# Sums of squares as products with a block of ones in the feed-forward stage, a cross stage in another order, and an unrolled feed-forward loop

## What was changed

In the cross stage the sums of squares of pairs 2 to 15 are gone; those of pairs 0 and 1, which the first feed-forward tile needs, are made once, in the middle of the stage. Query block 1's shift by its maximum moves from a TensorE product to VectorE, the banks of keys and queries are shared otherwise, some copies change engine, and all lists are in another order, with three pairs a step in place of four. In the feed-forward stage GpSimd squares `y` and splits the square in two, TensorE multiplies both parts by a 128x128 block of ones so that each row gets the sum over its half, and VectorE guards and inverts the full 128x512 norms in eight parts a tile. The three loops on the chip are written out. The second copy of the normalised rows (`keep`) is gone.

```diff
-        vector_shifts, tensor_shifts = [0, 2], [1, 3]
-        k_set, q_set = (1, 0, 1, 0), (0, 1, 1, 0)
+        vector_shifts, tensor_shifts = [0, 1, 2], [3]
+        k_set, q_set = (0, 1, 1, 1), (0, 0, 0, 1)
...
             # cross stage, gpsimd
-                def squares(i):
-                    pool.wait_ge(y_ready, i + 1)
...
                 for step in steps:
                     if live(old):
+                        divide(old, 0)
                         divide(old, 1)
                     if live(mid):
                         low_x(mid)
                     if live(old):
+                        divide(old, 2)
                         divide(old, 3)
+                    if live(new) and new > 0:
+                        low_c(new)
+                    if step == 5:
+                        first_rows_squares()
             # cross stage, tensor: the new list of a step
                 for step in steps:
                     new, mid, old = step, step - 1, step - 2
                     if live(old):
                         transpose_k(old, 3)
                         k_turn[old] = turns[0]
                     if live(mid):
                         project_k(mid, 0)
                     if live(old):
                         shift_q(old, 3)
                         transpose_q(old, 0)
                         keys_ctx(old)
                     if live(mid):
                         project_k(mid, 1)
                     if live(old):
                         transpose_q(old, 1)
+                    if step == 7:
+                        first_rows_sums()
                     if live(mid):
                         project_q(mid, 0)
+                        transpose_k(mid, 0)
+                        project_k(mid, 2)
+                        transpose_k(mid, 1)
+                        project_q(mid, 1)
                     if live(old):
+                        transpose_q(old, 2)
+                        mix(old)
                         transpose_q(old, 3)
                         q_turn[old] = turns[0]
                     if live(mid):
-                        project_q(mid, 1)
-                    if live(done) and done < last:
-                        sum_squares(done)
+                        project_k(mid, 3)
+                        project_q(mid, 2)
+                        transpose_k(mid, 2)
+                    if live(old) and old < last:
+                        output(old)
                     if live(mid):
+                        project_q(mid, 3)
...
             # cross stage: copies that change engine
             # scalar gains copy_k(mid, 0, 0), copy_k(mid, 2, 1), copy_g(old), copy_q(old, 0, 1)
             # vector gains shift_q(mid, 1), copy_q(old, 1, 1), copy_q(old, 2, 1)
...
             # feed-forward, gpsimd
+                def square_of(t, p):
+                    y = cross_y[:, 2 * t + p, :]
+                    pool.tensor_tensor(square[:, p, :], y, y, ALU.mult).then_inc(squared, 1)
+                def round_square(t, p):
+                    pool.tensor_copy(square_hi[:, p, :], square[:, p, :]).then_inc(square_hi_ready, 1)
+                def low_square(t, p):
+                    pool.tensor_tensor(square_lo[:, p, :], square[:, p, :], square_hi[:, p, :].bitcast(F32),
+                                       ALU.subtract).then_inc(square_ready, 1)
+                for p in range(2):
+                    square_of(1, p)
+                    round_square(1, p)
+                    low_square(1, p)
+                for t in range(NT):
                     for f in range(FC):
                         low(t, f)
+                        if t < last - 1 and f < 6:
+                            (square_of, round_square, low_square)[f % 3](t + 2, f // 3)
             # feed-forward, scalar
+                def norm_roots(t):
+                    act.wait_ge(guarded, norm_count(t, 1))
+                    act.activation(inv[:, :, :], inv[:, :, :], ACT.Sqrt).then_inc(norm_ready, 1)
             # feed-forward, vector
+                def invert(t, eighth):
+                    dve.wait_ge(norm_ready, t)
+                    part = inv[:, eighth // 4, P * (eighth % 4):P * (eighth % 4) + P]
+                    dve.reciprocal(part, part).then_inc(inv_ready, 1)
             # feed-forward, tensor
-                def spread_norms(t, p):
...
-                        ins = pe.transpose(norm_bank[:, P * n:P * n + P],
-                                           inv_wide[:, p, n, :, :].rearrange("p b c -> p (b c)"), ident[:, :])
+                def sums(t, p):
+                    pe.wait_ge(square_ready, norm_count(t, p))
+                    if t > 1:
+                        pe.wait_ge(guarded, norm_count(t - 1, p))
+                    pe.matmul(norm_bank(p), ones_r[:, :], square_hi[:, p, :], start=True, stop=False)
+                    pe.matmul(norm_bank(p), ones_r[:, :], square_lo[:, p, :], start=False, stop=True)\
+                      .then_inc(sums_done, 1)
...
                     for f in range(FC):
                         gate_up(t, f)
-                        if not last and f in (1, 3):
-                            spread_norms(t + 1, f // 2)
+                        if t == 0 and f == 0:
+                            pe.wait_ge(ones_ready, 4)
+                            for p in range(2):
+                                sums(1, p)
+                        if t < last - 1 and f in sums_at(t):
+                            sums(t + 2, sums_at(t).index(f))
```

More of the change, by code:

```diff
@@ L641, in _, with cross_phase @@
                 project(t, 1)
-def cross_phase(nc, ident, identb, x1, stats, cross, ctx_d, ctxT_d, out_y, sumsq, ffn_weights, ffn_w_in, g_d,
+def cross_phase(nc, ident, identb, x1, stats, cross, ctx_d, ctxT_d, out_y, ffn_weights, ffn_w_in, g_d,
                 g_scaled, xT_hi, xT_lo):
@@ L732, in cross_phase @@
         last = PAIRS - 1
-        steps = range(PAIRS + 3)
+        steps = range(PAIRS + 2)
         with nc.Block() as block:
@@ L797, in divide, with first_rows_squares @@
                     pool.wait_ge(q_ready, count(i, n, 1))
-                def squares(i):
-                    pool.wait_ge(y_ready, i + 1)
[L801 to L804, removed]
+                def first_rows_squares():
+                    pool.wait_ge(y_ready, 2)
+                    for p in range(2):
+                        pool.tensor_tensor(square[:, p, :], out_y[:, p, :], out_y[:, p, :], ALU.mult)\
+                            .then_inc(sq_ready, 1)
+                    pool.wait_ge(sq_ready, 2)
                 for step in steps:
-                    new, mid, old, done = step, step - 1, step - 2, step - 3
-                    if live(mid) and mid > 0:
-                        low_c(mid)
+                    new, mid, old = step, step - 1, step - 2
                     if live(old):
+                        divide(old, 0)
                         divide(old, 1)
[L812 to L815, removed]
                     if live(mid):
@@ L908, in _ @@
                         first_rows_norms()
+                    if live(mid):
+                        round_x(mid)
+                    if live(old):
+                        copy_q(old, 0, 1)
+                    if live(mid):
+                        exp_k(mid, 0)
                     if live(old):
                         copy_q(old, 1, 0)
[L911 to L917, removed]
                     if live(mid):
                         exp_k(mid, 1)
+                        copy_k(mid, 0, 0)
                         copy_k(mid, 0, 1)
+                        copy_k(mid, 1, 0)
+                        copy_k(mid, 1, 1)
+                    if live(old):
+                        copy_g(old)
+                        copy_q(old, 2, 0)
+                    if live(mid):
                         exp_k(mid, 2)
@@ L1076, in first_rows_normalise @@
                     for p in range(2):
-                        dve.tensor_scalar(x2[:, p, :], z[:, p, :], r_scale[:, p:p + 1], r_shift[:, p:p + 1],
+                        dve.tensor_scalar(x1[:, p, :], z[:, p, :], r_scale[:, p:p + 1], r_shift[:, p:p + 1],
                                           ALU.mult, ALU.add).then_inc(r_x2_ready, 1)
-                    for p in range(2):
-                        dve.tensor_scalar(x1[:, p, :], z[:, p, :], r_scale[:, p:p + 1], r_shift[:, p:p + 1],
-                                          ALU.mult, ALU.add)
                 def first_rows_low(p):
@@ L1092, in _ @@
                 for step in steps:
-                    new, mid, old, done = step, step - 1, step - 2, step - 3
+                    new, mid, old = step, step - 1, step - 2
                     if live(old):
[L1095 to L1098, removed]
+                        sum_q(old, 1)
+                        invert_k(old)
+                        invert_q(old, 1)
+                        sum_q(old, 2)
                     if live(new):
                         normalise(new)
```

(184 more changed lines are left out.)

187 lines of the change are left out of this document (79 added, 108 removed).

## The program it belongs to

```python
# x, ctx: (32, 64, 512) float32
x = layernorm(x + self_attention(x))                 # 32 heads of 16, causal
qh = softmax(Wq @ x, axis=channels of a head) / 8    # 8 heads of 64; 64 rows of x are the channels
kh = softmax(Wk @ ctx, axis=positions)
context = kh @ (Wv @ ctx).T                          # per head, 64 x 64
y = Wo @ (context.T @ qh) + bo                       # (32, 64, 512)
norm = maximum(sqrt(sum(y * y, axis=rows)), 1e-12)   # one norm for each of 512 columns
x = layernorm(x + y / norm * g * sqrt(64))
x = layernorm(x + (silu(x @ Wgate.T) * (x @ Wup.T)) @ Wdown.T)   # 512 -> 1792 -> 512
```

## The kernel as it stood

| what | value |
| --- | --- |
| time, median of 3 | 1064.37 us |
| profiled execution: time, span, granted clock | 1063.73 us, 1061.9 us, 0.983 |
| TensorE matmul busy | 1009.1 us (95%), 8160 matmuls |
| VectorE, ScalarE, GpSimd busy | 659.2 (62%), 552.8 (52%), 425.5 us (40%) |
| GpSimd `e*q_inv` and `square`, 128x512 | 1045 ns and 1.04 us each |
| first feed-forward product | at 745.96 us |

### Its profile

The page is one execution under the profiler, slowest core; times in us unless marked ns, Lnnn a source line. Parts: engine busy times, 40 slices in busy tenths (PEclk is TensorE's granted clock), DMA queues, the critical chain, the costliest instruction groups (busy, mean ns, idle before and its releaser), DMA issues. The chain is left out here.

```text
span 1061.9 us, 21774 instructions
## 1 busy us (share of the span) xinstructions
PE 1009.1 (95%) x8160; PEld 755.7 (71%) x8160; DVE 659.2 (62%) x1274; ACT 552.8 (52%) x1150; POOL 425.5 (40%) x412
## 2 busy tenths in 40 slices
PE   5899999999976999999999999998999999999996
PEld 5788888888854666666666666664677777777774
DVE  4455456555544998888888888887443543544433
ACT  5333333333433877777777777774334334334332
POOL 4344334323360565555555555553222222222221
PEclk9999999999996999999999999999899999999999
DMA  7312202211215522222222222200000000000001
GB/s 235 83 22 61 59 2 61 61 39 23 41 31 184 143 50 52 55 66 50 51 50 61 64 57 51 50 12 1 2 1 21 19 1 20 20 0 20 20 1 40
DMA packets 47668, 49.91 MB, mean 47 GB/s; under 512 B 21728, under 2 KB 31712, under 8 KB 47584
## 3 DMA queue, kind: packets, MB, share of 16 engines
q1 hardware_dynamic: 47584, 48.78, 17.4%
HBM read 31.99 MB, written 4.19 MB: 34 GB/s over the span
## 5 line engine op out<-in xcount | busy, mean ns | idle before, releaser
L795 POOL TENSOR_TENSOR e<-e,q_inv 128x512 f32<-128x512 f32 x128 | 131.1, 1045 | 171.5 <-DVE q_inv L971 169.0
L1402 POOL TENSOR_TENSOR h_lo<-h,h_hi 128x256 f16<-128x256 f32 x112 | 74.9, 669 | 222.5 <-ACT h_hi L1435 221.6
L1523 DVE TENSOR_TENSOR h<-ps_c,gate 128x256 f32<-128x256 f32 x112 | 47.1, 421 | 160.3 <-ACT gate L1431 160.2
L1431 ACT ACTIVATE gate<-ps_c 128x256 f32<-128x256 f32 x112 | 42.9, 383 | 190.7 <-PE ps_c L1596 190.6
L227 POOL TENSOR_TENSOR prob<-prob,neg_max 128x512 f32<-128x512 f32 x64 | 65.4, 1043 | 191.6 <-DVE neg_max L400 191.6
L1596 PE MATMUL ps_c<-x2T_hi,wg 128*128 128x256 f16 x448 | 104.7, 274 | 3.3 <-DVEq L1465 3.3
L1596 PE MATMUL ps_c<-x2T_lo,wg 128*128 128x256 f16 x448 | 104.6, 274 | 0.0
L1596 PE MATMUL ps_c<-x2T_lo,wu 128*128 128x256 f16 x448 | 104.6, 274 | 0.0
L1596 PE MATMUL ps_c<-x2T_hi,wu 128*128 128x256 f16 x448 | 104.6, 274 | 0.0
L942 DVE TENSOR_REDUCE k_max<-ps_b 128x1 f32<-128x512 f32 x128 | 79.9, 676 | 19.2 <-PE ps_b L1176 19.2
L845 ACT ACTIVATE e<-ps_b,k_max 128x512 f32<-128x512 f32 x128 | 87.2, 695 | 8.2 <-DVE k_max L942 8.1
(11 more groups left out here) (171 smaller groups left out, 2453.3 us busy)
## 6 DMA issues: line engine op xcount, KB each, us to landing
c_raw<-in_ctx SPq DMA_DIRECT2D x32, 256.0 KB, 3.8
x_raw<-y SPq DMA_DIRECT2D x64, 128.0 KB, 2.3
xT<-in_xT SPq DMA_DIRECT2D x8, 512.0 KB, 7.3
xb<-in_x SPq DMA_DIRECT2D x8, 512.0 KB, 5.6
k_diag<-kT SPq DMA_DIRECT2D x64, 64.0 KB, 2.9
ctxT<-in_ctxT SPq DMA_DIRECT2D x32, 128.0 KB, 2.4
out<-result SPq DMA_DIRECT2D x8, 512.0 KB, 2.8
wg<-in_wgT SPq DMA_DIRECT2D x1, 1792.0 KB, 8.7
```

The costliest lines, as they stand in the source:

```text
L795: pool.tensor_tensor(es, es, q_inv[:, n, b, :].unsqueeze(2).broadcast_to([P, XH, HW]), ALU.mult)\
L1402: pool.tensor_tensor(h_lo[:, f, :], h[:, f % 2, :], h_hi[:, f, :], ALU.subtract).then_inc(h_ready, 1)
```

## Measured

New time over old: 1.0108, so slower.

The changed kernel takes 1076.11 us (median of 4 runs, 1075.04 to 1076.81) against 1064.71 us in the same rounds: ratio 1.0108, 95% interval 1.0096 to 1.012. It is slower by 11.4 us, where 1052 us was forecast.

What follows compares the result with a forecast made beforehand. TensorE was taken to set the pace in the cross stage. The terms -18 + 5 + 1 + 1 = -11, and about 1 us less at the seam of the stages, gave 1052 us, range 1040 to 1067.

Steps and rivals of the forecast that it cites:

- the products which leave the cross stage are worth 18 us: Cross stage, TensorE: dropped products of squares save about 11 us, one shift moved to VectorE 7 us.
- some waits must appear on TensorE there, 5 us: Cross stage: with VectorE at 91%, ScalarE at 86% and fewer banks, TensorE waits 0.3 us a pair, 5 us.
- The forecast's 20 us of ScalarE in 23.5 us: Cross stage: ScalarE gets about one more microsecond, near 20 us of a 23.5 us pair, given as 86%.
- four products replace eight transposes, near even, perhaps 1 us lost: Feed-forward stage, TensorE: four 512-column products a tile replace eight transposes, perhaps 1 us lost in all.
- about 2 us of wait at its start: Feed-forward start: GpSimd's six operations before the first sums cost about 2 us, partly paid by semaphore increments that go.
- the reciprocals fit in VectorE's idle half: Feed-forward stage: eight reciprocals a tile, 0.95 us for 128 columns, fit in VectorE's idle half.
- The strongest way to the other side: Cross stage: TensorE waits each step for a bank, 1.5 us a pair, 24 us against 18: 1071 us; slower given 0.17.

Runs made afterwards that it cites:

- both delays: Changed kernel with products with ones after gate-up blocks 5 and 8, not 4 and 7, and the first tile's after block 1, not 0: 1058.35 us.

## Review

### Why the prediction was wrong

The main cause: the change moved the norms of the cross output into the feed-forward stage as a chain over four engines (GpSimd squares and splits, TensorE sums, ScalarE roots, VectorE reciprocals), and each engine does its link in the middle of the list with which it serves the feed-forward products. TensorE, which had not waited once in tiles 1 to 6 before, now stands still behind these links. With the chain left out, the changed kernel took 1039.13 us; with it, 1076.11 us, and 1064.71 us before. The feed-forward stage went from 316 to 346 us while the cross stage fell from 420 to 401 us.

- **That the products which leave the cross stage are worth 18 us: right.** The cross stage became 18.8 us shorter, and a pair fell from 24.76 to 23.51 us, the 0.81 + 0.44 us read between the starts of the neighbouring products.
- **That some waits must appear on TensorE there, 5 us: wrong.** TensorE was busy for 120.00 of 120 us with VectorE at 89% and ScalarE at 84%. A busy share alone gave no reason for a wait: in that stretch no operand came late. (The forecast's 20 us of ScalarE in 23.5 us are 85%, not 86%.)
- **That in the feed-forward stage four products replace eight transposes, near even, perhaps 1 us lost, with about 2 us of wait at its start: this is the step that failed.** The products themselves were sized well (0.57 us for two, against 0.44 us for four transposes). What was left out is when their operand is ready in the tiles. The forecast put a wait for GpSimd only at the start of the stage and gave none in the tiles a price. In each of tiles 1 to 5 TensorE was idle for 2.5 us and the tile 3.36 us longer, 16.8 us in all. With the products issued one block later, and nothing else changed, a tile took 1.87 us less and the kernel 1062.17 us. GpSimd's low part of the square was late for two reasons: it stands behind a low part of `h` that waits for ScalarE, and two GpSimd instructions ahead of the product took some 0.9 us longer than elsewhere while VectorE did the add of the next tile, whose norms it now reads from SBUF. No run parted the two.
- **The root was not priced at all.** One ScalarE instruction of 1.04 us over 1024 columns was put behind the small root that already stood between two table loads of 1.28 us. Before, TensorE had no wait there; now it waited 0.87 us in each tile for the low part of `h`. With the root cut to 4 columns that wait was gone and a tile took 0.85 us less. The Trainium skill, page "ScalarE activation tables: per-element evaluation and per-set limits", states in the section "What a function is on this engine" that two functions of different sets are one table load (1283 ns) apart; the trace agrees with 1.28 us, and gate to root and back pays it twice.
- **That the reciprocals fit in VectorE's idle half: they fit in the sum, not in the place.** VectorE stayed at 59%, but two of them (1.75 us) stand just ahead of the next tile's low operand, for which TensorE waits 0.28 us a tile. In the first tile two more stand ahead of the normalisation, in a chain that ends with 3.0 us of wait before the transposes. This is read from the order of the trace; no run moved the reciprocals alone.
- **The start was missed by most: 14.4 us in place of about 1.** The wait for GpSimd's first six operations was sized nearly right (0.65 + 1.85 us in place of 2), but not what it brings: the clock was granted at 0.50 from 734 to 738 us. With the first four products one block later, and 1.9 us less idle time, the clock was full from 734 us, the tile 4.1 us shorter and the kernel at 1070.21 us. Later in the first tile came waits of 2.04 and 3.02 us that the forecast did not have; the clock fell to 0.64 behind the first of them. With the root cut to 4 columns both were 0.85 us shorter. Of TensorE's clock the Trainium skill, page "TensorE: Matmul & The Clock Gate", section "What's actually happening", says that "the default state is throttled, and activity releases the throttle"; the rows agree.
- **The strongest way to the other side was named in the wrong stage.** It had TensorE wait in the cross stage for banks behind work that queues on engines at 90%, 24 us against 18 us of gain, and 1071 us. Waits behind queued work came, but in the feed-forward stage, on engines that are at most 59% busy; that 24 us lie near the 30 us lost there is chance.
- **That the written-out loops cost time** was a rival after the fact. The last full tile, which makes no sums for a later one, took 37.52 us against 38.38 us before, and without the chain a full tile took 37.51 us: the code's length costs nothing that shows.

What stays open: with both delays the first tile still took 48.67 us, against 40.41 us without the chain; of these 8.3 us no run takes more apart than the root, which gave 3.2 us in that tile when it was cut to 4 columns in the kernel without the delays. Ten executions of the kernel with the products of the tiles one block later spread from 1058.03 to 1067.5 us, and only one was profiled. The second dip of the clock comes behind a wait of 2.0 us in two traces and not in a third with the same wait, and the profile does not say what decides it.

### What to carry to other kernels

When work moves from a full stage to one with idle engines, check each link against the list of its engine: what stands ahead of it, what that waits for, and when the consumer arrives; a busy share of 40% hides an operand that is 1.1 us late in every tile. Issue the consumer on the bound engine a block later than the operand can be ready, if nothing needs its result soon: here two block numbers took the kernel from 1076.11 to 1058.35 us, of which the traces show 15.2 us in the feed-forward stage. At the seam of two stages, give the bound engine work that is ready: an idle microsecond there was paid a second time in the clock (1.9 us less idle time made the first tile 4.1 us shorter).

### What the runs showed of the hardware that was not expected

GpSimd and VectorE slowed one another when VectorE's add read both of its tensors from SBUF. While VectorE did the add of the next tile, whose norms it now reads from SBUF,

```profile
833.92 0.68 DVE L1525 TENSOR_TENSOR scaled<-inv,cross_y 128x512 f32<-128x512 f32 x1
834.64 1.04 DVE L1527 SCALAR_TENSOR_TENSOR z<-scaled,g_scaled,y 128x512 f32<-128x512 f32 x1
```

GpSimd's low part of `h`, 0.67 us at 829.57, took 1.13 us at 834.00, and the low part of the square 1.71 us where it took 1.27 us in tile 0; VectorE's second instruction took 1.04 us where the same one at the seam of the stages took 0.75:

```profile
720.69 0.75 DVE L1062 SCALAR_TENSOR_TENSOR e<-c_raw,g_scaled,y 128x512 f32<-128x512 f32 x1
...
748.57 1.27 POOL L1439 TENSOR_TENSOR f_square_lo<-f_square,f_square_hi 128x512 fp32r<-128x512 f32 x1
```

All 14 low parts of `h` that meet the add in the changed kernel took 1.13 to 1.20 us, all others that the timeline lists singly 0.67 or 0.68. In the kernel before, where the first instruction of the add takes the norms from PSUM (`ps_c`), they met it as well and GpSimd lost nothing:

```profile
790.51 0.68 DVE L1474 TENSOR_TENSOR scaled<-ps_c,cross_y 128x512 f32<-128x512 f32 x1
...
790.52 0.67 POOL L1402 TENSOR_TENSOR h_lo<-h,h_hi 128x256 f16<-128x256 f32 x1 [4.37 <-ACT h_hi L1435]
```

That is some 0.9 us of lateness on GpSimd ahead of the product that waited 1.12 us, so it may be most of that wait. No run here took this overlap away alone, so its share is not shown. Without the chain it costs TensorE nothing: with the chain left out the low parts of `h` still took 1.20 us beside the add, and TensorE was never idle in a full tile. The Trainium skill, page "SBUF — State Buffer", section "SBUF: two separate sides", says that the two engines share a port pair as "an exclusive lock, not a bandwidth split", also against a VectorE operation with two SBUF inputs; the lengths here fit that, for the low part of `h` ends 0.53 us after the VectorE instruction that it met at its start, whether it took 1.13 or 1.20 us.

And the lower clock lasted longer where TensorE had waits: in the changed kernel, with waits of 0.65 and 1.85 us, its products come at the full rate only some 12 us into the feed-forward stage, against 3.6 us in the kernel before, where products followed one another without a pause.
